# Moving the SBUF-to-SBUF operations of a sixteen-wide attention to GpSimd, and emptying spare PSUM banks first in each slot

**Profiler page.** How to read it: one execution, slowest core, us unless ns; L and a number is a source line. 1 busy time by engine, 2 the same in 40 slices (tenths; PEclk the granted TensorE clock), 3 DMA queues, 4 the chain that set the end, 5 groups by cost and what they waited for, 6 DMA issues and landing times. The chain is left out here.

```text
span 3340.5 us, 40103 instructions
## 1 busy us (share of the span) xinstructions
PE 2860.0 (86%) x15056; PEld 2307.4 (69%) x15056; DVE 1906.1 (57%) x3235; ACT 1362.3 (41%) x2388; POOL 1215.4 (36%) x646
## 2 busy tenths in 40 slices
PE   7999999998788787878666677899999999999977
PEld 6787778777555555546455455778888877878865
DVE  4544433555666666646435545776666677666662
ACT  3333333332364555562232222454453445445341
POOL 4454445443364555563022032233232323323222
PEclk9999999999898888889778778999999999999998
DMA  3222222222000000002111120000000000000001
GB/s 113 89 99 85 91 90 94 92 91 79 10 20 1 20 1 10 1 1 79 51 39 47 42 73 35 20 29 28 21 20 20 20 20 29 28 21 20 20 26 54
DMA packets 30085, 144.18 MB, mean 43 GB/s; under 512 B 4176, under 2 KB 4560, under 8 KB 29920
## 3 DMA queue, kind: packets, MB, share of 16 engines
q1 hardware_dynamic: 29920, 141.95, 12.5%
HBM read 139.85 MB, written 2.10 MB: 42 GB/s over the span
## 5 line engine op out<-in xcount | busy, mean ns | idle before, releaser
L618 POOL TENSOR_TENSOR w_lo<-raw,w_hi 128x1024 fp32r<-128x1024 f32 (+1 forms) x284 | 565.8, 2004 | 640.3 <-ACT w_hi L773 638.1
L685 POOL TENSOR_TENSOR a_p_lo<-a_prob,a_p_hi 128x1024 fp32r<-128x1024 f32 x144 | 342.5, 2383 | 297.6 <-PE Y L2057 153.9
L773 ACT ACTIVATE w_hi<-raw 128x1024 fp32r<-128x1024 f32 (+1 forms) x268 | 221.2, 843 | 321.9 <-PE Y L418 125.6
L416 PE MATMUL W<-xt_hi,w_hi 128*128 128x512 f32 (+1 forms) x672 | 265.5, 395 | 18.4 <-issue 7.5
L418 PE MATMUL W<-xt_lo,w_hi 128*128 128x512 f32 (+1 forms) x672 | 264.3, 393 | 0.0
L417 PE MATMUL W<-xt_hi,w_lo 128*128 128x512 f32 (+1 forms) x672 | 263.7, 392 | 0.0
L1031 ACT ACTIVATE a_prob<-W,a_nmax 128x256 f32<-128x256 f32 (+7 forms) x256 | 190.1, 742 | 171.8 <-DVE a_nmax L1574 170.7
L921 ACT ACTIVATE a_prob<-W 128x1024 f32<-128x1024 f32 x144 | 147.1, 1022 | 272.3 <-PE W L2018 263.5
L1593 DVE TENSOR_TENSOR a_pt_lo<-Y,a_pt_hi 128x512 fp32r<-128x512 f32 (+3 forms) x384 | 210.6, 552 | 75.9 <-ACT a_pt_hi L1039 73.7
L1039 ACT ACTIVATE a_pt_hi<-Y 128x512 fp32r<-128x512 f32 (+3 forms) x384 | 186.8, 491 | 135.4 <-PE Y L2219 134.0
L1452 DVE TENSOR_REDUCE a_tops<-W 128x2 f32<-128x1024 f32 (+3 forms) x160 | 140.3, 902 | 161.8 <-PE W L2018 160.5
(11 more groups left out here) (311 smaller groups left out, 7407.9 us busy)
## 6 DMA issues: line engine op xcount, KB each, us to landing
raw<-in_weights SPq DMA_DIRECT2D x170, 768.0 KB, 4.1
x<-in_x SPq DMA_DIRECT2D x2, 1024.0 KB, 7.3
out<-x SPq DMA_DIRECT2D x1, 2048.0 KB, 7.4
f_bias<-in_ffn_b SPq DMA_DIRECT2D x6, 256.0 KB
a_bias_qkv<-in_att_qkv_b SPq DMA_DIRECT2D x1, 768.0 KB
f_own_block<-in_own_block SPq DMA_DIRECT2D x2, 256.0 KB
a_bias_o<-in_att_o_b SPq DMA_DIRECT2D x1, 256.0 KB
a_cos<-in_rope_cos SPq DMA_DIRECT2D x1, 256.0 KB
```

The source lines that it names most:

```text
L416: nc.tensor.matmul(o, a_hi, b_hi, start=start, stop=False)
L618: nc.gpsimd.tensor_tensor(w_lo[to][:, lo:hi], raw[:, slot, lo:hi], w_hi[to][:, lo:hi].bitcast(F32), ALU.subtract).then_inc(sem(f"w_lo_{par ...
L685: nc.gpsimd.tensor_tensor(m1.p_lo[n % 2][:, :, :], m1.prob[n % 2][:, :, :], m1.p_hi[n % 3][:, :, :].bitcast(F32), ALU.subtract).then_inc(s ...
L773: nc.scalar.activation(w_hi[slot][:, lo:hi], raw[:, slot, lo:hi], ACT.Sign if sign else ACT.Copy)\
```

**Old kernel.**

| what | value |
|---|---|
| median time (3 runs) | 3341.57 us (3340.38 to 3342.08) |
| the profiled execution: its time / its span | 3342.3 / 3340.5 us |
| busy over the span: PE, DVE, ACT, POOL | 86%, 57%, 41%, 36% |
| stretch 850 to 1510 us (most of the attention): PE, DVE, ACT, POOL busy | 521.46, 410.61, 359.40, 359.89 us of 660.00 |
| granted TensorE clock in that stretch / over the span | 0.86 / 0.921 |
| DVE 850 to 1530 us: `a_q_parts<-a_qkv` L1427, `a_k_parts<-a_qkv` L1428 | 16.9 and 12.7 us, 30 times each |
| GpSimd's low part of the probabilities (L685), in all | 144 times, 342.5 us, mean 2383 ns |

**Reference program.**

```python
def _L1_attn_ref(x, Wq, bq, Wk, bk, Wv, bv, Wo, bo):
    B, L, D, H = (32, 64, 512, 32)
    HD = D // H
    b, l, d = x.shape
    h, hd = (H, HD)
    q = (x @ Wq.T + bq).reshape(b, l, h, hd).transpose(0, 2, 1, 3)
    ...
    scores = jnp.einsum('bhqd,bhkd->bhqk', q, k) / math.sqrt(hd)
    causal = jnp.tril(jnp.ones((l, l), bool))
    scores = jnp.where(causal, scores, -jnp.inf)
    att = jax.nn.softmax(scores, axis=-1)
    out = jnp.einsum('bhqk,bhkd->bhqd', att, v)
    out = out.transpose(0, 2, 1, 3).reshape(b, l, d)
    return out @ Wo.T + bo
...
x = x + _L1_attn_ref(_layernorm(x, axis=-1), ...)
```

**Change tried.** Three groups of operations go from VectorE to GpSimd: the low remainders of q, k and v (`parts`), the two columns that carry the row maxima into the parts of q (in `top`; the reduction itself stays on VectorE and signals through a new semaphore `a1_top_found`), and the sum of the two halves of the normalised output (`summed`, out of `norm`), which gets a slot of its own, one after `norm`. GpSimd does them ahead of the low part of the slot's probabilities. ScalarE and VectorE go through a slot in another order: first what empties spare PSUM banks, then the chunk's exponent or maximum.

```diff
--- before.py
+++ after.py
@@ -97,6 +97,7 @@
     w["av_out"] = pairs(6, 11)
     w["turn_av"] = pairs(7, 12)
     w["norm"] = pairs(8, 13)
+    w["sum"] = pairs(9, 14)
     w["turn_o"] = [((g, h), group * g + (36, 42)[h]) for g in range(4) for h in range(2)]
     w["o_hi"] = later(w["turn_o"], 1)
     w["o_lo"] = later(w["turn_o"], 1)
@@ -696,7 +697,45 @@
                     pool.wait_ge(sem("w_lo_a"), n + 1)
                     pool.sem_inc(sem("w_lo_b"), 1)
 
+                def parts(p, h):
+                    g, v = divmod(p, 4)
+                    pool.wait_ge(sem("a1_parts_hi"), 2 * p + h + 1)
+                    at = slice(h * TT, (h + 1) * TT)
+                    qkv, q, k = m1.qkv[(2 * g + h) % 3], m1.q_parts[p % 2], m1.k_parts
+                    src = lambda i: qkv[:, v, i, :].rearrange("p (n d) -> p n d", d=HD1)
+                    nc.gpsimd.memset(q[:, at, 3, 0:2].bitcast(F32), 0.0)
+                    nc.gpsimd.tensor_tensor(q[:, at, 1, :], src(0), q[:, at, 0, :].bitcast(F32), ALU.subtract)
+                    nc.gpsimd.tensor_tensor(k[:, at, 2, :], src(1), k[:, at, 0, :].bitcast(F32), ALU.subtract)
+                    both = m1.v[p % 4][:, h * HT:(h + 1) * HT, :].rearrange("p t (e c) -> p t e c", e=2)
+                    nc.gpsimd.tensor_tensor(both[:, :, :, HD1:2 * HD1], qkv[:, v, 2, :].rearrange("p (t e d) -> p t e d", t=HT, e=2),
+                                            both[:, :, :, 0:HD1].bitcast(F32), ALU.subtract).then_inc(sem("a1_parts_lo"), 1)
+
+                def top(p, h):
+
+                    pool.wait_ge(sem("a1_top_found"), 2 * p + h + 1)
+                    at = slice(h * TT, (h + 1) * TT)
+                    q = m1.q_parts[p % 2]
+                    nc.gpsimd.tensor_copy(q[:, at, 3, 0], m1.top[:, at]).then_inc(sem("a1_top_hi"), 1)
+                    pool.wait_ge(sem("a1_top_hi"), 2 * p + h + 1)
+                    nc.gpsimd.tensor_tensor(q[:, at, 3, 1], m1.top[:, at], q[:, at, 3, 0].bitcast(F32), ALU.subtract)\
+                        .then_inc(sem("a1_top"), 1)
+
+                def summed(p, h):
+                    g, v = divmod(p, 4)
+                    pool.wait_ge(sem("a1_normed"), 2 * p + h + 1)
+                    if g and v == 0:
+                        pool.wait_ge(sem("a1_o_turned"), 2 * (g - 1) + h + 1)
+                    dst = m1.o[:, h * HT:(h + 1) * HT, v * 2 * HD1:(v + 1) * 2 * HD1].rearrange("p t (e d) -> p t e d", e=2)
+                    both = m1.parts[:, :, :].rearrange("p (t e) c -> p t e c", e=2)
+                    nc.gpsimd.tensor_tensor(dst, both[:, :, :, 0:HD1], both[:, :, :, HD1:2 * HD1], ALU.add).then_inc(sem("a1_o"), 1)
+
                 for n in slots1:
+                    for key in due1["top"].get(n, []):
+                        top(*key)
+                    for key in due1["sum"].get(n, []):
+                        summed(*key)
+                    for key in due1["parts_lo"].get(n, []):
+                        parts(*key)
                     if 0 <= n < SLOTS * PAIRS:
                         lower(n)
                     for i in due1["lo"].get(n, []):
@@ -978,17 +1017,18 @@
                     act.sem_inc(sem("w_hi_b"), 1)
 
                 for n in slots1:
+
+                    for key in due1["av_out"].get(n, []):
+                        av_out(*key)
+                    for key in due1["o_hi"].get(n, []):
+                        o_hi(*key)
+                    for key in due1["turned"].get(n, []):
+                        turned(*key)
                     if 0 <= n < SLOTS * PAIRS:
                         exponent(n)
                         upper(n)
-                    for key in due1["av_out"].get(n, []):
-                        av_out(*key)
-                    for key in due1["turned"].get(n, []):
-                        turned(*key)
                     for key in due1["parts_hi"].get(n, []):
                         parts(*key)
-                    for key in due1["o_hi"].get(n, []):
-                        o_hi(*key)
                     for i in due1["hi"].get(n, []):
                         convert(i)
 
@@ -1417,19 +1457,6 @@
                     src = Y[:, 2 + bank1["project", (g, t)], 0:3 * P].rearrange("p (v i c) -> p v i c", v=4, i=3)
                     nc.vector.tensor_tensor(dst, src, m1.bias_qkv[:, g, :, :, :], ALU.add).then_inc(sem("a1_qkv"), 1)
 
-                def parts(p, h):
-                    g, v = divmod(p, 4)
-                    dve.wait_ge(sem("a1_parts_hi"), 2 * p + h + 1)
-                    at = slice(h * TT, (h + 1) * TT)
-                    qkv, q, k = m1.qkv[(2 * g + h) % 3], m1.q_parts[p % 2], m1.k_parts
-                    src = lambda i: qkv[:, v, i, :].rearrange("p (n d) -> p n d", d=HD1)
-                    nc.vector.memset(q[:, at, 3, 0:2].bitcast(F32), 0.0)
-                    nc.vector.tensor_tensor(q[:, at, 1, :], src(0), q[:, at, 0, :].bitcast(F32), ALU.subtract)
-                    nc.vector.tensor_tensor(k[:, at, 2, :], src(1), k[:, at, 0, :].bitcast(F32), ALU.subtract)
-                    both = m1.v[p % 4][:, h * HT:(h + 1) * HT, :].rearrange("p t (e c) -> p t e c", e=2)
-                    nc.vector.tensor_tensor(both[:, :, :, HD1:2 * HD1], qkv[:, v, 2, :].rearrange("p (t e d) -> p t e d", t=HT, e=2),
-                                            both[:, :, :, 0:HD1].bitcast(F32), ALU.subtract).then_inc(sem("a1_parts_lo"), 1)
-
                 def turned(p, h):
                     dve.wait_ge(sem("a1_k_turned"), 2 * p + h + 1)
                     if p >= 3:
@@ -1440,7 +1467,7 @@
                 def maximum(p, b):
                     dve.wait_ge(sem("a1_scores"), SLOTS * p + b + 1)
                     if p and b == 0:
-                        dve.wait_ge(sem("a1_top"), 2 * p)
+                        dve.wait_ge(sem("a1_top_found"), 2 * p)
                     if b in DIAGONAL:
                         i = SCORE[b][0][0]
                         ins = nc.vector.tensor_reduce(m1.tops[:, i:i + HT, :, 0].rearrange("p i e -> p e i"),
@@ -1456,13 +1483,11 @@
                 def top(p, h):
 
                     dve.wait_ge(sem("a1_max"), SLOTS * p + (SLOTS if h else 3))
-                    at = slice(h * TT, (h + 1) * TT)
-                    chain.link(nc.vector.tensor_reduce(m1.top[:, at], m1.tops[:, h * HT:(h + 1) * HT, :, :].rearrange("p i e n -> p (i e) n"),
-                                                       AX, ALU.max, negate=True))
-                    q = m1.q_parts[p % 2]
-                    chain.link(nc.vector.tensor_copy(q[:, at, 3, 0], m1.top[:, at]))
-                    nc.vector.tensor_tensor(q[:, at, 3, 1], m1.top[:, at], q[:, at, 3, 0].bitcast(F32), ALU.subtract)\
-                        .then_inc(sem("a1_top"), 1)
+                    if p:
+                        dve.wait_ge(sem("a1_top"), 2 * (p - 1) + h + 1)
+                    nc.vector.tensor_reduce(m1.top[:, h * TT:(h + 1) * TT],
+                                            m1.tops[:, h * HT:(h + 1) * HT, :, :].rearrange("p i e n -> p (i e) n"),
+                                            AX, ALU.max, negate=True).then_inc(sem("a1_top_found"), 1)
 
                 def turned_top(p, h):
                     dve.wait_ge(sem("a1_top_turned"), 2 * p + h + 1)
@@ -1480,12 +1504,6 @@
                     chain.link(nc.vector.reciprocal(m1.rsum[:, :], av[:, :, 2 * HD1]))
                     nc.vector.tensor_tensor(m1.parts[:, :, :], av[:, :, 0:2 * HD1], over(m1.rsum[:, :], 2 * HD1), ALU.mult)\
                         .then_inc(sem("a1_normed"), 1)
-                    dve.wait_ge(sem("a1_normed"), 2 * p + h + 1)
-                    if g and v == 0:
-                        dve.wait_ge(sem("a1_o_turned"), 2 * (g - 1) + h + 1)
-                    dst = m1.o[:, h * HT:(h + 1) * HT, v * 2 * HD1:(v + 1) * 2 * HD1].rearrange("p t (e d) -> p t e d", e=2)
-                    both = m1.parts[:, :, :].rearrange("p (t e) c -> p t e c", e=2)
-                    nc.vector.tensor_tensor(dst, both[:, :, :, 0:HD1], both[:, :, :, HD1:2 * HD1], ALU.add).then_inc(sem("a1_o"), 1)
 
                 def o_lo(g, h):
                     dve.wait_ge(sem("a1_o_hi"), 2 * g + h + 1)
@@ -1500,24 +1518,23 @@
                     nc.vector.tensor_tensor(x[:, t, :], Y[:, 2 + bank1["wo", (g, t)], :], x[:, t, :], ALU.add).then_inc(sem("x_ready"), 1)
 
                 for n in slots1:
+
+                    for key in due1["norm"].get(n, []):
+                        norm(*key)
+                    for key in due1["o_lo"].get(n, []):
+                        o_lo(*key)
+                    for key in due1["add"].get(n, []):
+                        add(*key)
+                    for key in due1["turned_top"].get(n, []):
+                        turned_top(*key)
+                    for key in due1["turned"].get(n, []):
+                        turned(*key)
+                    for key in due1["bias"].get(n, []):
+                        bias(*key)
```

(14 more changed lines are left out.)

**Predicted.** TensorE was taken to bound the attention, with its largest waits ending on VectorE. About 60 us of waits and 10 us from the clock, together about 70 us, gave 3272 us, range 3225 to 3325.

**Outcome.** The kernel now needs 4.5% less time.

The changed kernel takes 3191.07 us (median; 3183.97 to 3193.93) against 3340.98 us before it in the same comparison: ratio 0.9549, 95% interval 0.9532 to 0.9565, or 150 us less. The span of the profiled execution is 3189.8 us.

What follows compares the result with a forecast made beforehand.

Steps and rivals of the forecast that it cites:

- What makes VectorE late are small operations between SBUF tensors.: In the sixteen-wide attention, small SBUF-to-SBUF operations cost VectorE 150 us and delay the maxima and banks TensorE waits for.
- the sum: For the attention: about 60 us of waits removed and 10 us from a higher clock, together about 70 us.
- Half to two thirds of 112 us of waits go, about 60 us.: Of TensorE's 112 us of waits for VectorE in the attention, 55 to 75 us go, say 60.
- The granted clock rises to 0.88 and gives 10 us.: A steadier TensorE in the attention gets perhaps 0.88 instead of 0.86, worth 10 us of its 521 us busy time.
- GpSimd takes the work at about 0.3 us for 128 elements, 65 us in all, and stays off the path on average.: In the attention, 32 units near 2 us each add about 65 us, bringing GpSimd to 425 us, off the path on average.
- The feared way to a slower kernel: 224 small strided GpSimd operations, about 1 us each, delay the probabilities' low halves TensorE needs: near 3365 us; slower 0.10.
- VectorE is held while GpSimd works in SBUF.: In the attention, an eight-element VectorE cast took 2.27 us, ending as GpSimd subtractions did; VectorE seems held by GpSimd's SBUF work.

**Why the prediction was wrong.**

The direction was right and the size wrong: 3272 us was forecast (3225 to 3325), 3191 us was measured, and the gain was 150 us instead of 70. The main cause of the outcome is the order of work within a slot, VectorE's above all: with the order alone changed the kernel took 3230 us, 110 us less, and with VectorE's order alone 3254 us, 86 us less. With the move of the operations to GpSimd alone it took 3272 us, 68 us less.

- **"What makes VectorE late are small operations between SBUF tensors."** This is the step that failed. They are long because GpSimd holds them, and their 150 us did go; but what made the banks late was mostly that VectorE took a maximum first, which has to wait for scores that TensorE makes in the same slot. TensorE's waits for VectorE's spare banks were 69.6 us before, 42.0 with the move alone and 16.1 with the order alone. What the held operations did make late are above all the maxima: TensorE's waits for those were 33.2 us before, 11.3 with the move alone and 38.1 with the order alone. With the move alone VectorE was busy 267 us of the 586 us stretch and still had no idle time ahead of the projection's bank; with the order alone, all the held operations still on it, it waited 35.5 us for that bank to be filled. In the kernel before, a bank filled at 1194.79 us was read at 1197.55 us, behind two maxima. The prediction counted the order into the same sum as the move, as a help to it, and gave it no term of its own. With the move alone the kernel took 3272 us, the very number that was forecast: the sum had in effect priced the move and nothing else. That the two agree so closely is luck, since the move alone took 38 us of idle and 31 us of busy time from TensorE, where 60 and 10 were forecast.
- **Half to two thirds of 112 us of waits go, about 60 us.** Mis-sized, for the same reason: TensorE's waits for VectorE in the attention fell from 108 to 11 us, and its idle time from 134.9 to 43.3 us, 92 us. The move alone took away 38 us of the idle time, the order alone 67 us. The two overlap: alone they gain 68 and 110 us of time, together 150, not 178; an operation that is held costs little once the bank has been emptied ahead of it. With 144 copies, most of them held, put ahead of the maxima of the changed kernel, 134 us more of VectorE cost 24 us.
- **The granted clock rises to 0.88 and gives 10 us.** This was the largest single error: the clock rose to 0.95 and TensorE's busy time for the same matmuls fell from 520.1 to 458.7 us, 61 us. The levels are 1.2 and 2.4 GHz. By the trace's clock records 157 us of TensorE's busy time lay at the lower level before, 41 us after. One place shows how: after a wait of 2.96 us for VectorE four transposes took 1.11 us, where the four before the wait, of the same form, had taken 0.63; the granted clock was 1.00 from 1430 to 1432 us, while TensorE was idle, and 0.50 from 1433 to 1439 us. These are the rows of the kernel before:

```profile
1429.18 2.39 POOL L685 TENSOR_TENSOR a_p_lo<-a_prob,a_p_hi 128x1024 fp32r<-128x1024 f32 x1 [6.15 <-PE Y L2057]
1429.18 0.63 PE L1999 MATMUL Y<-ident,a_q_parts 128*128 128x128 f32 x4
1429.30 2.41 DVE L1427 TENSOR_TENSOR a_q_parts<-a_qkv,a_q_parts 128x128 fp32r<-128x128 f32 x1
...
1432.04 0.68 DVE L1500 TENSOR_TENSOR x<-Y,x 128x512 f32<-128x512 f32 x1
...
1432.77 1.11 PE L1999 MATMUL Y<-ident,a_k_parts 128*128 128x128 f32 x4 [2.96 <-DVE x L1500]
```

 At that ratio of 1.8 the 116 us less at the lower level are worth about 50 us, an estimate: most of the 61. Across the kernels measured the clock mostly rises as the idle time falls (134.9 us at 0.86 before, 97.0 at 0.92 with the move alone, 43.3 at 0.95 with the change). The sum of the idle time doesn't settle it, though: with ScalarE's order alone the clock was 0.88 at 134.4 us, and with the copies in the changed kernel it stayed at 0.95 at 66.7 us, where the order alone, changed in the kernel before, had 0.92 at 68.1 us. No run changed the clock by itself, so that the steadier TensorE is its cause is argued, not shown.
- **GpSimd takes the work at about 0.3 us for 128 elements, 65 us in all, and stays off the path on average.** Nearly right: 0.46 us for 128 elements, 77 us in all, GpSimd busy 418 us of 502. TensorE's waits for GpSimd in the changed kernel are 18 us, from 5.5. The feared way to a slower kernel (1 us for each small operation) didn't come: those of eight elements took 0.2 us.
- **VectorE is held while GpSimd works in SBUF.** Right, and shown by copies of eight elements added to the changed kernel (median 1011 ns, and every one of over 0.2 us ended with a GpSimd operation, to within 0.25 us) against reductions at the same place (168 ns). The Trainium skill says so in "SBUF — State Buffer", section "SBUF: two separate sides": an instruction of VectorE with two SBUF inputs, or in a mode that uses both ports, and one of GpSimd that reads SBUF exclude each other for the whole instruction. The traces agree: subtractions with two SBUF inputs took up to 2.5 us and fp32 copies up to 4.6 us, the reduction with one input never more than 0.18 us; which mode the copies ran in no trace shows. That a hold is there says nothing of what it costs; that was read from the runs.

What stays open: VectorE's order alone puts the banks ahead of the maxima and also the remainders of q, k and v behind everything; these two weren't tried apart. With the move alone, where those remainders are gone from VectorE and the maxima still stand in front, 42.0 of the 69.6 us of waits for banks stayed, which speaks for the first as the larger part. The rows above show that the second counts too: there a remainder held for 2.41 us stood ahead of the addition to `x` that frees the bank.

**What to carry to other kernels.**

When an engine that empties PSUM banks is late, look at what stands ahead of the emptying in its own order before looking at how busy it is: no idle time ahead of an emptying instruction (0.0 us in 24 of them here) means that the full buffer waits for the engine every time. What that costs stands in the producer's own list of waits (69.6 us of TensorE's here). Put what gives a buffer back ahead of what waits for data of the same round; here that alone, on both engines, was worth 110 us and cost no instruction. And price a removed stall of TensorE twice, once as idle time and once through the clock that its matmuls get afterwards: here 92 us and 61 us. The second price is no fixed share of the first: with the 144 copies on VectorE, TensorE was idle 23 us longer than in the changed kernel, and its busy time grew by 6 us only.

**What the runs showed that was not expected.**

- An engine's added time can be cheap: 134 us more on VectorE, in 144 copies behind the emptying of the banks, cost 24 us, while the order of VectorE's operations in the kernel before was worth 86 us without changing one of them.
- ScalarE's order alone left TensorE's idle time as it was (134.4 against 134.9 us), and the kernel was still 13 us faster, with a granted clock of 0.88 against 0.86 in the stretch: with the same idle time in all, 124 us of TensorE's busy time lay at the lower clock level instead of 157.
- GpSimd's subtraction of 128 elements took 0.46 us where VectorE's, not held, took 0.27 to 0.28 us. The Trainium skill's "GPSIMD Engine Reference", section "Engine selection", puts an operation with two inputs on GpSimd at about twice VectorE's time and advises VectorE for it; the ratio here is 1.6 to 1.7, and the move still gained 39 us on top of the order (3230 to 3191 us). The likely reason is that on VectorE the operations were held: with the order alone the six kinds took 138 us there, and on GpSimd 74.
